# Reordered head, spectrum products split over two engines, and larger groups of filler products, in an eight-core four-layer kernel

### Which function is being tuned?

```python
# first mixer
up = einsum('bld,de->ble', u, in_w) + in_b            # then a causal 3-tap convolution per channel
x0, x1, v = split(uc)
h = sin(freq * (z @ mlp_w1 + mlp_b1))                  # a small network makes the long filter
h = sin(freq * (h @ mlp_w2 + mlp_b2))
h = sin(freq * (h @ mlp_w3 + mlp_b3)) @ mlp_wo
k = (h * decay(t)).T
vx = v * x1
y = irfft(rfft(vx, n=2 * L) * rfft(k, n=2 * L), n=2 * L)[..., :L]
out = ((y + vx * filt_bias) * x0).T @ out_w + out_b
# channel mix
xr, xk = mu_r * x + (1 - mu_r) * x_prev, mu_k * x + (1 - mu_k) * x_prev
out = sigmoid(xr @ W_r.T) * (relu(xk @ W_k.T) ** 2 @ W_v.T)
```

### Which lines change?

Head: the network's first loads are issued ahead of the two for the envelope, the second half of the tokens is loaded from SyncE's queue instead of ScalarE's, the statistics of the first half go ahead of the first sine argument, VectorE instead of ScalarE normalizes the second half, the filler products are regrouped, and `core.first` (zeros but for one row of ones) takes the identity's place in them. Mixer: the copies `xf` go away and VectorE reads the spectra in PSUM, in two pairs of banks in turn; the subtraction and addition (`combine`) of blocks 0 to 2 and of half of block 3 are done by GpSimd; ScalarE writes the output bias into PSUM (`seed_out`) where TensorE's `out_bias` made it by products. Channel mix and attention: the groups of filler products grow, and two new groups are added. The diff, cut to its core:

```diff
-        load(tcol[:, :, :].rearrange("p a b -> p (a b)"), t["times"], env_loaded)
-        load(dec[:, :], t["decay"].unsqueeze(0).broadcast_to([P, D]), env_loaded)
         for half in range(2):
             load(net_in[half * FILT:half * FILT + EMB, :], t["net_in"][half], mlp_loaded)
         load(bf[:, :], t["mlp_b_freq"], mlp_loaded)
+        load(tcol[:, :, :].rearrange("p a b -> p (a b)"), t["times"], env_loaded)
+        load(dec[:, :], t["decay"].unsqueeze(0).broadcast_to([P, D]), env_loaded)
         load(ws[1][:, :], t["mlp_w2"], net_loaded)
+        sp.dma_start(core.of(core.x, 1), core.tokens(t["u"], 1)).then_inc(core.x_loaded[1], 16)
...
         if k == 0:
             pe.wait_ge(vT_done, 2 * QT)
+        elif k == 1:
+            pe.wait_ge(up_done, 2 * len(ORDER))
         else:
-            pe.wait_ge(xf_done, k)
+            pe.wait_ge(crossed_product, k - 1)
         for n in range(2):
             for q in range(QT):
-                mm = pe.matmul(pF[n][:, :], grid[:, n, q, k * P:(k + 1) * P], flat(vT[:, QT * folded(k, n) + q, :, :]),
+                mm = pe.matmul(pSpectrum[k % 2][n][:, :], grid[:, n, q, k * P:(k + 1) * P], flat(vT[:, QT * folded(k, n) + q, :, :]),
                                start=q == 0, stop=q == QT - 1)
         mm.then_inc(f_mm, 1)
...
-    def out_bias(pe):
-
-        pe.wait_ge(core.made, 3)
-        pe.wait_ge(xf_done, KT)
-        pe.wait_ge(up_done, 2 * len(ORDER))
-        for n in range(4):
-            for i, to in out_tiles(n):
-                pe.matmul(to, core.first[:, :], outb[:, :], start=i % 2 == 0, stop=False, skip_group_check=True)
-
     def project_out(pe):
         for h in range(DH):
             pe.wait_ge(yv_done, h + 1)
+            pe.wait_ge(seeded, 2)
             for n in range(4):
                 for i, to in out_tiles(n):
                     mm = pe.matmul(to, yp[:, h, i * P:(i + 1) * P], wo[:, h, :], start=False, stop=h == DH - 1,
     def tensor(pe):
+        pe.wait_ge(core.made, 3)
+        core.fill(pe, bank[5], 7)
         layer(pe, 0)
+        core.fill(pe, bank[5], 7)
+        pe.wait_ge(v, 1 + LAYER)
+        core.fill(pe, bank[5], 2)
+        layer(pe, 1)
         pe.wait_ge(core.ident_loaded, 16)
-        core.keep_warm(pe, bank[7], 5)
-        layer(pe, 1)
-        core.keep_warm(pe, bank[7], 6)
         turn_tokens(pe, 0)
         layer(pe, 2)
+        turn_tokens(pe, 1)
         project(pe, 0, 0)
-        turn_tokens(pe, 1)
         for p in range(QT):
             sample(pe, p)
...
-        out_bias(pe)
...
-        act.dma_start(core.x[:, TT:TILES, :], core.tokens(t["u"], 1)).then_inc(core.x_loaded[1], 16)
...
-    def keep_spectrum(act, k):
-        act.wait_ge(f_mm, k + 1)
-        for n in range(2):
-            last = act.activation(flat(xf[k][:, n, :, :]), pF[n][:, :], ACT.Identity)
-        last.then_inc(xf_done, 1)
+    def seed_out(act, k):
+
+        act.wait_ge(crossed_product, k + 1 + (k == KT - 1))
+        act.wait_ge(rest_loaded, REST_COUNT)
+        for to in pSpectrum[k % 2]:
+            last = act.activation(to[:, :].rearrange("p (t d) -> p t d", t=2),
+                                  outb[:, :].unsqueeze(1).broadcast_to([P, 2, D]), ACT.Identity)
+        last.then_inc(seeded, 1)
...
         front.apply(act, core.of(core.xn, 0), core.of(core.x, 0), 0)
         sine(act, 1)
         take_tokens(act, 0)
-        front.apply(act, core.of(core.xn, 1), core.of(core.x, 1), 1)
+        take_tokens(act, 1)
         sine(act, 2)
-        take_tokens(act, 1)
...
-        keep_spectrum(act, 1)
         double(act, 3)
-        keep_spectrum(act, 2)
-        keep_spectrum(act, 3)
+        seed_out(act, KT - 2)
+        seed_out(act, KT - 1)
         keep_differences(act)
...
     def spectrum_of(k, n, cols):
-        return xf[k][:, n, :, cols].unsqueeze(1).broadcast_to([P, 2, 2, cols.stop - cols.start])
+        x = pSpectrum[k % 2][n][:, :].rearrange("p (s d) -> p s d", s=2)[:, :, cols]
+        return x.unsqueeze(1).broadcast_to([P, 2, 2, cols.stop - cols.start])
...
+    def direct_products(dve, k, h=None):
+
+        cols = columns(h)
+        rr, ii, ir, ri = parts_of(k, h)
+        dve.wait_ge(f_mm, k + 1)
+        dve.wait_ge(twice, k + 1)
+        if k >= 2:
+            dve.wait_ge(y_done, 2 * k - 3)
+        dve.tensor_tensor(rr, spectrum_of(k, 0, cols), filter_of(k, 0, cols), ALU.mult)
+        dve.tensor_tensor(ii, spectrum_of(k, 1, cols), filter_of(k, 1, cols), ALU.mult).then_inc(direct_product, 1)
+
+    def crossed_products(dve, k, h=None):
+
+        cols = columns(h)
+        rr, ii, ir, ri = parts_of(k, h)
+        if k >= 2:
+            dve.wait_ge(y_done, 2 * k - 2)
+        dve.tensor_tensor(ir, spectrum_of(k, 1, cols), filter_of(k, 0, cols), ALU.mult)
+        dve.tensor_tensor(ri, spectrum_of(k, 0, cols), filter_of(k, 1, cols), ALU.mult).then_inc(crossed_product, 1)
+
     def products(dve, k, h=None):
-
-        cols = slice(0, D) if h is None else slice(h * P, (h + 1) * P)
-        rr, ii, ir, ri = (pm[k % 2][n][:, :, :, cols] for n in range(4))
+        direct_products(dve, k, h)
+        crossed_products(dve, k, h)
+
+    def combine(engine, k, h=None):
+
+        rr, ii, ir, ri = parts_of(k, h)
         n = k + (h or 0)
-        dve.wait_ge(xf_done, k + 1)
-        dve.wait_ge(twice, k + 1)
-        dve.tensor_tensor(rr, spectrum_of(k, 0, cols), filter_of(k, 0, cols), ALU.mult)
-        dve.tensor_tensor(ii, spectrum_of(k, 1, cols), filter_of(k, 1, cols), ALU.mult).then_inc(direct, 1)
-        dve.tensor_tensor(ir, spectrum_of(k, 1, cols), filter_of(k, 0, cols), ALU.mult)
-        dve.tensor_tensor(ri, spectrum_of(k, 0, cols), filter_of(k, 1, cols), ALU.mult).then_inc(crossed, 1)
-        dve.wait_ge(direct, 2 * n + 1)
-        dve.tensor_tensor(rr, rr, ii, ALU.subtract).then_inc(direct, 1)
-        dve.wait_ge(crossed, 2 * n + 1)
-        dve.tensor_tensor(ir, ir, ri, ALU.add).then_inc(crossed, 1)
-        dve.wait_ge(direct, 2 * n + 2)
+        engine.wait_ge(direct_product, n + 1)
+        engine.tensor_tensor(rr, rr, ii, ALU.subtract).then_inc(combined, 1)
+        engine.wait_ge(crossed_product, n + 1)
+        engine.tensor_tensor(ir, ir, ri, ALU.add).then_inc(combined, 1)
+
+    def fold_products(dve, k, h=None):
+
+        rr, _, ir, _ = parts_of(k, h)
+        n = k + (h or 0)
+        y = yf[k % 2][:, :, :, columns(h)]
+        dve.wait_ge(combined, 2 * n + 1)
         if k >= 2:
             dve.wait_ge(i_mm, k - 1)
-        y = yf[k % 2][:, :, :, cols]
-        dve.tensor_tensor(y[:, :, 0, :], rr[:, :, 0, :], rr[:, :, 1, :], ALU.add).then_inc(real_done, 1)
-        dve.wait_ge(crossed, 2 * n + 2)
-        dve.tensor_tensor(y[:, :, 1, :], ir[:, :, 0, :], ir[:, :, 1, :], ALU.add).then_inc(imag_done, 1)
+        dve.tensor_tensor(y[:, :, 0, :], rr[:, :, 0, :], rr[:, :, 1, :], ALU.add).then_inc(y_done, 1)
+        dve.wait_ge(combined, 2 * n + 2)
+        dve.tensor_tensor(y[:, :, 1, :], ir[:, :, 0, :], ir[:, :, 1, :], ALU.add).then_inc(y_done, 1)
...
+        front_stats(dve, 0)
         sine_argument(dve, 0)
-        for b in range(NBLK):
-            front_stats(dve, b)
+        front_stats(dve, 1)
         sine_argument(dve, 1)
+        dve.wait_ge(front.done, 1)
+        front.apply_dve(dve, core.of(core.xn, 1), core.of(core.x, 1), 1)
         sine_argument(dve, 2)
...
         products(dve, 0)
         conv(dve, 4)
+        fold_products(dve, 0)
         conv(dve, 5)
         turn_filter(dve, 2)
         turn_filter(dve, 3)
-        for k in range(1, KT - 1):
-            products(dve, k)
-        for h in range(DH):
-            products(dve, KT - 1, h)
+        products(dve, 1)
+        direct_products(dve, 2)
+        fold_products(dve, 1)
+        crossed_products(dve, 2)
+        products(dve, 3, 0)
+        fold_products(dve, 2)
+        products(dve, 3, 1)
+        fold_products(dve, 3, 0)
+        combine(dve, 3, 1)
+        fold_products(dve, 3, 1)
...
+        combine(pool, 0)
+        combine(pool, 1)
+        pool.wait_ge(y_done, 4)
+        combine(pool, 2)
+        pool.wait_ge(y_done, 6)
+        combine(pool, 3, 0)
...
-        for n in (1, 2, 3):
+        for n, products in ((1, 5), (2, 5), (3, 6)):
             pe.wait_ge(hy["back"].done, n)
-            core.fill(pe, bank[7], 3)
+            core.fill(pe, bank[7], products)
         pe.wait_ge(front.done, 1)
-        core.fill(pe, bank[7], 3)
+        core.fill(pe, bank[7], 5)
     def fill_before_keys(pe):
+        core.fill(pe, bank[7], 4)
         pe.wait_ge(xT_done, 1)
-        core.fill(pe, bank[7], 3)
+        core.fill(pe, bank[7], 5)
         pe.wait_ge(dx_done, 1)
-        core.fill(pe, bank[7], 3)
+        core.fill(pe, bank[7], 5)
...
-        for done, n, products in ((hf_done, 1, 3), (hhi_done, 2, 2)):
+        for done, n, products in ((hf_done, 1, 4), (hf_done, 2, 3), (hhi_done, 2, 2)):
```

(23 more changed lines are left out.)

### What did one profiled run look like?

The page is one execution under the profiler, slowest core; times in us unless marked ns, Lnnn a source line. Parts: engine busy times, 40 slices in busy tenths (PEclk is TensorE's granted clock), DMA queues, the critical chain, the costliest instruction groups (busy, mean ns, idle before and its releaser), DMA issues.

```text
span 439.8 us, 5864 instructions; the slowest of 8 cores (433.4 to 439.8 us)
## 1 busy us (share of the span) xinstructions
PE 391.6 (89%) x2168; PEld 296.2 (67%) x2168; DVE 293.1 (67%) x631; ACT 236.9 (54%) x420; POOL 76.2 (17%) x95
## 2 busy tenths in 40 slices
PE   0789799878879968999899999999999998997993
PEld 0443344557657657677678888887898887686983
DVE  0749949997797894687664363723234875997966
ACT  3467646302354376541475676855554457857852
POOL 0200000000371442100110000003000221763704
PEclk9999989989969999999999999999999999998998
DMA  6900000600140000000029705000470039191002
GB/s 155 272 22 1 0 0 0 185 1 0 59 134 0 0 2 0 2 1 1 3 69 274 284 0 211 5 0 3 169 261 0 1 107 324 49 334 48 0 1 95
DMA packets 10299, 33.85 MB, mean 77 GB/s; under 512 B 3856, under 2 KB 6938, under 8 KB 8224
## 3 DMA queue, kind: packets, MB, share of 16 engines
q1 hardware_dynamic: 9072, 32.38, 22.8%
q10 hardware_dynamic: 1200, 1.11, 0.9%
HBM read 32.44 MB, written 1.05 MB: 76 GB/s over the span
## 4 chain that ended last, share of the span: by engine, by line
PE 69%; DVE 19%; ACT 5%; issue 3%; DMA 2%; POOL 2%; SPq 0%; DVEq 0%
PE bank L81 16%; PE bank L83 15%; PE bank L82 15%; PE bank L358 3%; PE bank L1212 2%; DMA mlp_b_freq<-mlp_b_freq_dram 2%; PE bank L1252 2%; PE bank L221 2%; PE bank L417 2%; PE bank L381 2%; PE bank L404 1%; PE bank L1736 1%; PE bank L908 1%; DVE ks L642 1%; PE bank L443 1%
## 5 line engine op out<-in xcount | busy, mean ns | idle before, releaser
L1321 DVE TENSOR_TENSOR gelu_lo<-bank,gelu_hi 128x512 fp32r<-128x512 f32 x64 | 43.7, 688 | 65.2 <-ACT gelu_hi L1316 65.1
L1310 ACT ACTIVATE bank<-bank,lv_b 128x512 f32<-128x512 f32 x48 | 31.6, 658 | 50.4 <-PE bank L83 49.8
L1316 ACT ACTIVATE gelu_hi<-bank 128x512 fp32r<-128x512 f32 x64 | 38.4, 600 | 2.0
L81 PE MATMUL bank<-hp_hi,lv_w_lo 128*128 128x512 f32 x96 | 37.9, 395 | 0.0
L83 PE MATMUL bank<-hp_hi,lv_w_hi 128*128 128x512 f32 x96 | 37.9, 394 | 0.0
L82 PE MATMUL bank<-hp_lo,lv_w_hi 128*128 128x512 f32 x96 | 37.8, 394 | 0.0
L1760 DVE SCALAR_TENSOR_TENSOR bank<-tw,gB,bank 128x512 f32<-128x512 f32 (+1 forms) x39 | 25.4, 651 | 1.1
L81 PE MATMUL bank<-gelu_hi,lv_w_lo 128*128 128x512 f32 x64 | 25.4, 397 | 0.0
L82 PE MATMUL bank<-gelu_lo,lv_w_hi 128*128 128x512 f32 x64 | 25.2, 394 | 0.0
L83 PE MATMUL bank<-gelu_hi,lv_w_hi 128*128 128x512 f32 x64 | 25.2, 394 | 0.0
L1111 DVE TENSOR_TENSOR la_sT<-bank,causal 128x512 f32<-128x512 f32 x32 | 19.8, 681 | 6.8 <-PE bank L1212 6.7
(11 more groups left out here) (293 smaller groups left out, 1007.7 us busy)
## 6 DMA issues: line engine op xcount, KB each, us to landing
tw<-experts_dram SPq DMA_DIRECT2D x8, 2304.0 KB, 11.7
lv_w_whole<-cms_w_dram SPq DMA_DIRECT2D x6, 1024.0 KB, 9.8
x<-u_dram ACTq DMA_DIRECT2D x2, 512.0 KB, 7.4
grid<-grid_dram SPq DMA_DIRECT2D x1, 1024.0 KB, 8.6
back_grid<-back_grid_dram SPq DMA_DIRECT2D x1, 1024.0 KB, 11.4
wi<-in_w_dram SPq DMA_DIRECT2D x1, 768.0 KB, 5.8
out_dram<-z SPq DMA_DIRECT2D x3, 256.0 KB, 2.2
hy_wo<-out_w_dram SPq DMA_DIRECT2D x1, 256.0 KB, 11.5
```

The source lines that it names most:

```text
L81: pe.matmul(out, w_lo, x_hi, start=start, stop=False, **kw)
L1310: act.activation(self.bank(n)[:, :], self.bank(n)[:, :], ACT.Gelu_apprx_tanh, bias=bias).then_inc(self.gelu_done, 1)
L1316: act.activation(self.parts[n % RING][0][:, :], self.bank(n)[:, :], ACT.Identity).then_inc(self.hi_done, 1)
L1321: dve.tensor_tensor(lo[:, :], self.bank(n)[:, :], hi[:, :].bitcast(F32), ALU.subtract).then_inc(self.lo_done, 1)
```

### How fast was the old version?

| | us |
|---|---|
| time before, median of 2 runs | 445.37 (442.44 to 448.29) |
| the profiled execution's own time | 442.01 |
| span of its slowest core, core 3 | 439.8 (the 8 cores: 433.4 to 439.8) |
| busy in that span: TensorE, VectorE, ScalarE, GpSimd | 391.6, 293.1, 236.9, 76.2 |

### Did it help?

Change in run time: -2.8%.

The changed kernel takes 430.98 us (median of 11 runs) against 442.83 us before (median of 10 runs); the ratio is 0.972 with a 95% interval of 0.968 to 0.976, so it is about 12.3 us faster. The ratio leaves out the runs in which the cores of a die showed a lower granted clock than the others, among them the two of 442.58 and 454.99 us.

A forecast was written before the change was run, and what follows sets the result against it. Latency was taken to bound the kernel where the change acts, in chains of engine waits; 3 + 6 + 2 = 11 us off the profiled 442 to 445 us gave 432.5 us, range 426 to 439.

The forecast's parts named there:

- Time saved in the chains reaches the end: Chains of engine waits ahead of TensorE's long final stretch of products: time saved there reaches the end in full.
- The mixer, 6 us: Mixer, VectorE sets the pace: 8.4 us of its operations go to GpSimd, of which 6 us remain as gain.
- The 2.5 us given back: Mixer, ahead of the last filter block: about 2.5 us lost because VectorE would then wait for TensorE and ScalarE.
- The price of a GpSimd step: Mixer: GpSimd takes 1.29 us for 512 columns, so by estimate 2.4 us for 1024.
- Its two steps of a block fit: Mixer: GpSimd's two steps of a block just fit behind the VectorE work put between.
- The bias products had to go to cash this in: Mixer, TensorE ahead of the last inverse: removing 3.6 us of output bias products is needed for the 6 us, not added.
- The head, 3 us: Head: loads reordered, first half's statistics ahead and second normalization on VectorE shorten the 8.89 us bias-wait chain by 3 us.
- no more: Head: gain capped at 3 us because the envelope's own load comes later and its exponentials precede the first sine.
- The channel mix, 2 us: Channel mix: larger filler groups hold the clock longer (it fell to 0.83, then 0.50), shortening transposes and key products by 2 us.
- The way to the other side: Mixer engines slow each other, half-clock fillers stand in the path: all gains eaten, 447 us; chance of slower 0.03.

### Why was the prediction right, and where its terms were off?

The forecast was 432.5 us, 11 us less than 442 to 445 us, as a sum of 3 us in the head, 6 us in the mixer and 2 us in the channel mix. Measured were 430.98 against 442.83 us (ratio 0.972, 0.968 to 0.976). In the profiles the three parts gave 5.1, 7.4 and 1.3 us: the first two terms were too small and the third too large, and that the sum came within 1.5 us is in part luck. The main cause is GpSimd's share of the mixer: with its subtractions and additions put back on VectorE, and all else as in the changed kernel, the time is 436.6 us, a ratio of 0.989 (0.986 to 0.992), so some 7.5 of the 12.3 us are gone. The head is the second part: with the head as before the ratio is 0.980 (0.976 to 0.985), some 3.6 us.

**Time saved in the chains reaches the end: right.** In the median core the span fell by 437.3 - 423.0 = 14.3 us. The three stretches that changed gave 5.1 + 7.4 + 1.3 = 13.8 us, and the medians of all others up to the first scores stayed within 0.01 us. The slowest core, which sets the time, gained less, 439.8 - 427.4 = 12.4 us: on the two slowest cores of the changed kernel the first forward products ran at a lowered clock, 5.75 and 5.99 us instead of 3.70, and the mixer took 47.4 and 47.6 us instead of 45.3. The forecast had no term for this; the kernel before shows it too, on two cores in one profile and three in another.

**The mixer, 6 us: right on a core with full clock, too small by the clock.** The forecast took 8.4 us of VectorE's work away (the subtractions and additions of three and a half of four blocks) and gave 2.5 us back to a wait ahead of the last filter block. From the first forward product to the first output product the best core took 51.19 us before and 45.29 us after: 5.9 us. VectorE's last sum ends 47.28 us after the first forward product before (core 4, full clock), 46.99 us with only the subtractions and additions back on VectorE, and 41.41 us after: 5.6 us come from GpSimd's share, and the end of the copies, with the spectra read in PSUM and the steps in their new order, gave 0.3 us by itself. The 2.5 us given back were right in size and not in reason: VectorE's wait there is 0.49 us, and 1.48 us went into a convolution step that ran beside GpSimd. The price of a GpSimd step was estimated at 2.4 us for 1024 columns, which 1.29 us for 512 alone does not give (twice that is 2.58 us), and measured at 2.36 us. Its two steps of a block fit as forecast: on core 0 VectorE shows no idle time from the second block's products to its last sum.

What the forecast didn't have is that the same move also kept the clock. TensorE waits for VectorE ahead of the third inverse transform, 2.8 us before and 1.75 us after; before, that transform's 16 products took 5.1 to 6.7 us at a lowered clock on six of eight cores instead of 3.7 us; after, they kept full clock on all. The kernel before, core 1 with windows around the start of these products (the granted clock stands after the five engines), then core 4, which kept full clock:

```profile
93.17 5.20 PE L417 MATMUL bank<-back_grid,yf 128*128 128x256 f32 x16 [2.79 <-DVE yf L699]
```

```profile
87.00:93.20 6.20, 3.41 (x17) 2.71 (x15) 6.20 (x8) 1.05 (x2) 0.00 (x0) 0.97 0.00 0
93.20:98.00 4.80, 4.80 (x16) 4.00 (x17) 4.80 (x10) 0.00 (x0) 0.00 (x0) 0.69 0.02 3
```

```profile
92.00 3.69 PE L417 MATMUL bank<-back_grid,yf 128*128 128x256 f32 x16 [2.78 <-DVE yf L699]
```

With the work back on VectorE the wait is 4.4 us, and the last 32 products take 8.9 to 10.1 us on all eight cores instead of 7.2 us, at a granted clock of 0.54 in the core looked at. So the median core gained 7.4 us.

**The bias products had to go to cash this in: right.** TensorE's products for the output bias were said to add nothing of their own. Put back ahead of the last inverse transform, they lengthen the mixer by 3.45 us (48.75 instead of 45.30 us) on cores with full clock: more than half of the 5.9 us would be lost. The two savings overlap, 5.6 + 3.45 us undone one at a time against 5.9 us together, so they are not to be summed.

**The head, 3 us: too small.** The reason given for "no more" was right as a mechanism: the envelope's load, now behind the network's, and its exponentials, with ScalarE's table load of 1.28 us behind them, stand ahead of the first sine, and the chain to the sampling products runs through them on seven of eight cores. The network's bias was said to share the queues with the second half of the tokens; the profile of before has that half on ScalarE's queue and the bias on SyncE's. But this moved the first sine only from 14.6 to 12.3 us in the median, and the stretch behind it became shorter too, from 12.6 to 10.1 us, as the statistics of the tokens and half of their normalization left it. The first is 2.3 us, the second 2.5 us, and 5.1 us by the start of the products that sample the filter, which end the head (medians of eight cores, which need not add up). The forecast had counted the whole as 3 us. The size isn't a fixed one: in a second profile of the kernel before, the first sine came at 13.9 us and the gain was 4.0 us; with the head undone in the changed kernel it was 3.6 us. With the order of the loads alone undone, sampling starts 1.6 us later.

**The channel mix, 2 us: right mechanism, 1.3 us.** The larger groups of filler products keep the clock at 1.00 where it fell to 0.50, and the first key products take 3.5 us on every core instead of 4.8 us; with the small groups put back, 5.5 us. But the forecast also counted the transposes ahead of them. They are faster, 1.1 us on every core instead of 1.9 to 2.0 us on seven of eight, and this bought nothing: the stretch from the first output product to the key products is 20.70 us before and after, because VectorE's chain of statistics ends last there. The groups in front of the attention gave nothing, and on two of eight cores, where they ran at a lowered clock, took 0.9 and 1.1 us more.

**The way to the other side, GpSimd and VectorE slowing each other and filler products at half clock in the path: both happened, at a small price.** One convolution step on VectorE took 2.76 us beside a GpSimd step instead of 1.28 us. That is 1.5 us, but ahead of a wait for the last filter block, 0.49 us long on core 0, which would else have been longer by as much. Three of the later sums, on the path, took 0.87, 0.73 and 0.55 us instead of 0.68, 0.68 and 0.41 us, 0.4 us together. Filler products at a lowered clock stood in the path in front of the attention on the two cores just named: 18 of them took 3.87 and 3.75 us at a granted clock of 0.54 and 0.59, against 2.62 us at 1.00 on core 0.

### What carries over to other kernels?

Before moving work from the engine that sets the pace to an idle one, follow the pace through to the next wait: here some 8 us of VectorE's work gave 5.9 us, and 3.45 us of these only because TensorE's bias products left the same stretch. Shortening a wait of TensorE can pay twice, once by the wait and once by the clock of the products behind it, so read the granted clock of the stretch that follows. Filler products pay where the first real products behind them would run at half clock on the path (here 1.3 us); in front of the attention, where the stretch kept its 15.75 us with the small groups, larger ones gave nothing and cost about 1 us on the cores where they themselves ran at a lowered clock.

### What did the runs show of the hardware?

GpSimd's subtractions and additions read and write SBUF. A VectorE step with both inputs in SBUF was held up by such a step that ran at the same time, and steps with one input in PSUM were not. The rows are VectorE's and GpSimd's timelines of the changed kernel, core 0:

```profile
57.02 1.21 DVE L700 TENSOR_TENSOR pm<-bank,ks 128x1024 f32<-128x1024 f32 x1
59.05 2.76 DVE L650 SCALAR_TENSOR_TENSOR x<-up,sw,x 128x1024 f32<-128x1024 f32 x1 [0.81 <-ACT x L531]
61.84 1.28 DVE L652 SCALAR_TENSOR_TENSOR x<-up,sw,x 128x1024 f32<-128x1024 f32 x1
```

```profile
56.05 2.37 POOL L711 TENSOR_TENSOR pm<-pm 128x1024 f32<-128x1024 f32 x1 [42.08 <-DVE pm L691]
58.38 2.35 POOL L713 TENSOR_TENSOR pm<-pm 128x1024 f32<-128x1024 f32 x1
```

The product at 57.02 us, one input in PSUM, keeps its 1.21 us beside GpSimd. The convolution step at 59.05 us ends at 61.81 us, 1.08 us after GpSimd's step ends at 60.73 us, and the next one, alone, takes 1.28 us. In the kernel with the subtraction and addition back on VectorE, where GpSimd is idle in this stretch, the same step took 1.28 us (core 5):

```profile
58.07 1.28 DVE L650 SCALAR_TENSOR_TENSOR x<-up,sw,x 128x1024 f32<-128x1024 f32 x1 [0.81 <-ACT x L531]
```

The Trainium skill, SBUF — State Buffer, section "Who interferes with whom", says that a VectorE instruction with two inputs in SBUF contends with a GpSimd instruction that reads SBUF, and that one with at most one input there, outside its two-port modes, doesn't. The trace agrees, with 2.76 against 1.28 us for the first and 1.21 us unchanged for the second. The products that read the spectra in PSUM kept their pace beside GpSimd; how they would have fared with the copies in SBUF was not tried.
